# Sixteen picked tiles a body in place of twelve, and masked and kept stored feature by feature, in a message-passing layer on one core

## Chip, cores, metric

One NeuronCore of a Trainium2 chip runs the whole layer as one program. The metric is device microseconds of one execution; the kernel before takes 3713.1 us as the median of three runs (3711.42 to 3714.54).

## What is computed

A layer of a graph network on 12500 nodes of 64 features, with 400000 edges sorted by their target node and 16 features an edge, all in fp32:

```python
m_in = concatenate([x[src], x[dst], edge_attr], axis=-1)
h = silu(m_in @ W1 + b1)
messages = silu(h @ W2 + b2)
agg = segment_sum(messages, dst, num_segments=x.shape[0])
out = layernorm(x + silu(concatenate([x, agg], axis=-1) @ W3 + b3))
```

## The kernel before

**Windows.** The edges are cut into 390 windows of 1024 edges (8 tiles of 128 rows; a partition holds 8 edges that follow one another) and a rest of 5 tiles. As the targets are sorted, a window's edges belong to at most 48 nodes that follow one another. For each window `edge_in[:, v % 12, tile, :]` holds for every edge 48 columns that mark its target among the window's nodes, the 64 features of its source node, and its own 16 features: 128 columns in all. There are twelve such slots. The kernel looks at the data once and takes this path, or a general one that plays no part here.

**Source rows.** GpSimd fetches the source rows: one indirect DMA (line 489) for each tile, 128 rows of 256 bytes. It runs up to twelve windows ahead; `refill` waits until TensorE has transposed the window that held the slot before (s_in_T).

**Picked tiles.** In 12 of the 24 windows of a body the last tile is not fetched: TensorE picks its rows from `parts`, a copy of x in on-chip memory, as two parts whose sum is x. `find_rows` (line 794) splits the 128 node numbers into a key and a place on VectorE; `spread_keys` (1064) spreads the keys over the partitions with a matmul; `make_rows` (811) compares them with 7 x 128 keys; `pick_piece` (1072) multiplies the result with `parts`, 512 columns at a time. A tile has 13 pieces of two matmuls: seven of round 0 add up in one PSUM bank, six of round 1 in another. Each bank then holds 8 candidate rows of 64 features for every edge; `pick` (817) keeps the one that is meant, with a product for round 0 and a predicated copy for round 1, in `kept`; `place_rows` (829) sums `kept` over its 8 places and writes the 64 features into `edge_in`.

**A step.** Step u computes window u. TensorE (line 1105): transposes of window u + 1 into `in_ps` (1023); S, that is sum_messages of window u - 1 (1060); second layer of window u (1047); first layer of window u + 1 (1041, 1042). VectorE (885): add_messages of window u - 1 (792), bias (764), `prepare` of window u + 3 (746 to 750), and pair_messages (775 to 786). In a tile of 128 rows a partition's 8 edges lie in order, and at most two nodes are met in a partition: `every` sums all eight messages (775), `masked` keeps those of the second node (777), line 782 sums these, and line 786 takes the difference; S multiplies both sums with the marks of the targets. ScalarE copies `in_ps` to `in_T` (569), and applies silu after each layer (573, 577).

**Places.** A step has three places where work for the picks is put: after S, after the second layer, after the first. A body of 24 steps has 72 places, and piece p of a body's 12 x 13 = 156 is put at place p x 72 // 156. VectorE does its part in the same places, in `beside` (835): find_rows of the next tile where a tile begins (BEGUN), pick of round 0 where its seventh piece is (HALF), make_rows of the next tile one place later (KEYED), pick of round 1 and place_rows where the last piece is (ENDED). On VectorE the place after S is ahead of bias, the place after the second layer is between `prepare` and pair_messages, and the place after the first layer is behind pair_messages. The tiles go to the windows TARGET, three windows behind their last piece.

**Body and rest.** 16 bodies of 24 windows are followed by six windows and the rest, without picks. From the second body on, a lot of 768 finished nodes is taken through the last layer and the norm beside the windows (update, add_term, mean, squares, variance, normalise). SP loads the windows' node terms after each first layer, and the edges' numbers in chunks of 8 windows.

```python
def spot(piece):
    return piece * SPOTS // (PER_BODY * NP)
```

Of the kernel before, what the change touches and what calls it, by code (L numbers as in the profile page):

```python
# [23 lines left out]
def gnn_layer(nc, x, src, dst, edge_attr, W1, b1, W2, b2, W3, b3, out):  # L24
# [3 lines left out]
    P = 128  # L28
    N, H = x.shape
    E, D = edge_attr.shape  # L30
    T = 8
# [9 lines left out]
    OH, XS, EA = slice(0, WIN), slice(WIN, WIN + H), slice(WIN + H, P)  # L41
# [5 lines left out]
    C = HT * P  # L47
# [5 lines left out]
    S = 12  # L53
# [20 lines left out]

    PER_BODY = 12
    PICKED = T - 1
    PARTS = 2
    HB = C // H  # L80
    ROUNDS = 2
# [4 lines left out]
    NP = len(PIECES)  # L86
    assert P * PLACES * (1 << (SETS - 1).bit_length()) > NPAD and PER_BODY % 2 == 0
    AFTER_SUMS, AFTER_SECOND, AFTER_FIRST = range(3)
    SPOTS = 3 * B

    def spot(piece):
        return piece * SPOTS // (PER_BODY * NP)

    KEY_MASK = sum(P * PLACES << i for i in range((SETS - 1).bit_length())) + P - 1
    BEGUN = [spot(i * NP) for i in range(PER_BODY)]
    HALF = [spot(i * NP + sum(r == 0 for r, _ in PIECES) - 1) for i in range(PER_BODY)]
    ENDED = [spot(i * NP + NP - 1) for i in range(PER_BODY)]
    KEYED = [min(h + 1, e) for h, e in zip(HALF, ENDED)]
    TARGET = [e // 3 + 3 for e in ENDED]
    assert len(set(t % B for t in TARGET)) == PER_BODY and max(TARGET) < B + S  # L100
    FIRST_PICK, BODY_OF = min(TARGET), {t % B: i for i, t in enumerate(TARGET)}
# [20 lines left out]
    with ctx:  # L122
        def sb(name, shape, dt=F32):
            return ctx.enter_context(nc.sbuf_tensor(name, shape, dt))
# [4 lines left out]
        def sem(name):  # L129
            return ctx.enter_context(nc.semaphore(name))  # L130
# [6 lines left out]
        edge_in = sb("edge_in", [P, S, T, P])  # L137
# [42 lines left out]
        find = sb("find", [P, 2])  # L180
        key_diag = sb("key_diag", [P, P])
        hot_place = [sb("hot_place0", [P, 2, HB]), sb("hot_place1", [P, 2, HB], I32)]
        kept = sb("kept", [P, HB, H])
        rows_T = sb("rows_T", [P, 2, SETS, P], F32R)

        dst_rel = sb("dst_rel", [P, 2, T])
# [1 line left out]
        h_T = sb("h_T", [P, C])  # L188
        msg = sb("msg", [P, HT, 2, H])
        beyond = sb("beyond", [P, 4, T])  # L190
        masked = sb("masked", [P, C])
        every = sb("every", [P, H])
        pair = sb("pair", [P, 2, 2, H])

# [67 lines left out]
        s_picked = sem("rows_picked")  # L262
# [63 lines left out]
        def done(k, v):  # L326

            return k * B + (v + 1)
# [323 lines left out]
        def _(dve):  # L652
# [113 lines left out]
            def pair_messages(k, v, tail=False):  # L766

                dve.wait_ge(s_msg, done(k, v))
                if tail:
                    for tile in range(TT, T):  # L770
                        at = tile % HT * P + tile // HT * H
                        ins = nc.vector.memset(z2_ps[:, at:at + H], 0.0)
                    ins.then_inc(s_cut, 1)
                    dve.wait_ge(s_cut, 1)
                nc.vector.tensor_reduce(every[:, :], z2_ps[:, :].rearrange("p (k f) -> p f k", f=H),  # L775
                                        AX.X, ALU.add).then_inc(s_every, 1)
                nc.vector.tensor_mul(masked[:, :].rearrange("p (c a f) -> p c a f", a=2, f=H),  # L777
                                     z2_ps[:, :].rearrange("p (c a f) -> p c a f", a=2, f=H),
                                     beyond[:, v % 4, :].rearrange("p (a c) -> p c a", a=2).unsqueeze(3).to_broadcast([P, HT, 2, H])
                                     ).then_inc(s_masked, 1)  # L780
                dve.wait_ge(s_masked, done(k, v))
                nc.vector.tensor_reduce(pair[:, v % 2, 1, :], masked[:, :].rearrange("p (k f) -> p f k", f=H),  # L782
                                        AX.X, ALU.add).then_inc(s_other, 1)
                dve.wait_ge(s_every, done(k, v))
                dve.wait_ge(s_other, done(k, v))
                nc.vector.tensor_sub(pair[:, v % 2, 0, :], every[:, :], pair[:, v % 2, 1, :]).then_inc(s_pair, 1)  # L786
# [30 lines left out]
            def pick(k, i, r):  # L817
                n = k * PER_BODY + i
                dve.wait_ge(s_round, n * ROUNDS + (r + 1))
                rows = pick_ps[r][:, :].rearrange("p (k f) -> p k f", f=H)  # L820
                hot = hot_place[r][:, i % 2, :].unsqueeze(2).to_broadcast([P, HB, H])
                if r == 0:
                    nc.vector.tensor_mul(kept[:, :, :], rows, hot).then_inc(s_picked, 1)
                else:
                    dve.wait_ge(s_picked, n * ROUNDS + 1)
                    dve.nop(nofuse=True)
                    nc.vector.copy_predicated(kept[:, :, :], hot, rows).then_inc(s_picked, 1)

            def place_rows(k, i):
                n = k * PER_BODY + i  # L830
                dve.wait_ge(s_picked, n * ROUNDS + ROUNDS)
                nc.vector.tensor_reduce(edge_in[:, TARGET[i] % S, PICKED, XS], kept[:, :, :].rearrange("p k f -> p f k"),  # L832
                                        AX.X, ALU.add).then_inc(s_row, 1)

            def beside(k, u, place):
# [49 lines left out]
            def step(k, u, first=False, with_picks=True, with_lot=False):  # L885
                if with_lot and u == LOT_READ + 1:
                    dve.wait_ge(lots.read, k)
                if not (first and u == 0):
                    add_messages(k, u - 1)
                if with_picks:  # L890
                    beside(k, u, AFTER_SUMS)
                add_bias(k, u)
                at = u + LEAD
                if not (isinstance(k, int) and k * B + at > FULL):
                    prepare(k, at, tail=isinstance(k, int) and k * B + at == FULL)
                if with_picks:
                    beside(k, u, AFTER_SECOND)
                if with_lot and u == LOT_ZC:
                    add_term(lots, k - 1, LT)
                if with_lot and u == LOT_MEAN:  # L900
                    mean(lots, k - 1, LT, k * 16)
                if with_lot and u == LOT_SQ:
                    squares(lots, k - 1, LT)
                if with_lot and u == LOT_SQ + 1:
                    variance(lots, k - 1, LT)
                if with_lot and u == LOT_NORM:
                    normalise(lots, k - 1, LT)
                pair_messages(k, u)
                if with_picks:
                    beside(k, u, AFTER_FIRST)  # L910
# [9 lines left out]
            with dve.If(general == 0):  # L920
                for g in range(LEAD):
                    if g >= 2:
                        dve.wait_ge(s_oh, g - 1)
                    prepare(0, g)
                find_rows(0, 0)
                make_rows(0, 0)
                for u in range(B):
                    step(0, u, first=True)
                with dve.Fori(1, BODIES) as k:
                    for u in range(B):  # L930
                        step(k, u, with_lot=True)
                for u in range(FULL - BODIES * B):
                    step(BODIES, u, with_picks=False)
                add_messages(0, FULL - 1)
                add_bias(0, FULL)
                pair_messages(0, FULL, tail=True)
                add_messages(0, FULL)
                dve.wait_ge(s_added, NG)
                nc.vector.memset(done_mark[:, :], 0.0).then_inc(s_sums, 1)
                with dve.If(late == 1):  # L940
                    redo(LOTS)
# [46 lines left out]
        def _(pe):  # L988
# [10 lines left out]
            for n in range(len(BANKS) + 1):  # L999
                if n < len(BANKS):  # L1000
                    a, b = BANKS[n]
# [6 lines left out]
                if n:  # L1008
                    a, b = BANKS[n - 1]
# [62 lines left out]
            def pick_piece(k, i, piece):  # L1072

                n = k * PER_BODY + i
                r, c = PIECES[piece]
                a = c * PLACES + r * HB
                b = min(NT, a + HB)
                if piece == 0:
                    pe.wait_ge(s_rowsT, n + 1)
                done_with = (r, c + 1) not in PIECES  # L1080
                for j in range(PARTS):
                    last = nc.tensor.matmul(pick_ps[r][:, 0:(b - a) * H], rows_T[:, i % 2, c, :],  # L1082
                                            parts[:, j, a:b, :].rearrange("p k f -> p (k f)"),
                                            start=(c == 0 and j == 0), stop=(done_with and j == PARTS - 1))
                if done_with:
                    last.then_inc(s_round, 1)
# [108 lines left out]
```

## Time and profile before

| | us |
|---|---|
| runs of before, median of three | 3713.1 |
| profiled execution | 3709.1 |
| its span, first to last instruction | 3707.3 |
| TensorE busy | 2941.7 (79%), mean granted clock 0.889 |
| VectorE busy | 2570.7 (69%) |
| GpSimd busy | 2777.6 (75%) |
| ScalarE busy | 1081.2 (29%) |

In the rows below PE is TensorE, PEld its loads of weights, DVE VectorE, ACT ScalarE, POOL GpSimd, SP SyncE. L489 is line 489 of the kernel. "z_ps L1047" is the second layer and "z_ps L1041" the first. What stands after "idle before" or in square brackets is the time that the engine was idle ahead of the instruction, and what ended it; "issue" is time in which it waited for nothing that the profile shows. Busy matmuls overlap, so times from the start of one instruction to that of the next tell more than their durations.

### The profile page before, as it was taken

The page shows a single profiled execution, that of the slowest core. Times are in us where ns is not written, and L with a number is a line of the kernel's source. Part 1 is how long each engine was busy: PE and PEld are TensorE (multiplying, and loading weights), DVE is VectorE, ACT ScalarE, POOL GpSimd, SP SyncE. Part 2 cuts the span into 40 slices and gives each one's busy share as a digit, 9 for nine tenths or more (in the row PEclk, how much of TensorE's full clock was granted, in tenths as well). Part 3 has the DMA queues.
Part 4 walks back from the last instruction along what each step waited for, and adds up shares of the span by engine and source line. Part 5 has one row for each costly group of instructions (what it writes and reads, how often), then busy time and mean ns, then how long its engine had stood idle before and what let it go on. Part 6 is the DMA issues. An engine that isn't in the chain of part 4 may idle for free.

```text
span 3707.3 us, 51553 instructions
## 1 busy us (share of the span) xinstructions
PE 2941.7 (79%) x15108; PEld 2075.6 (56%) x15108; DVE 2570.7 (69%) x5725; ACT 1081.2 (29%) x1687; POOL 2777.6 (75%) x2943
## 2 busy tenths in 40 slices
PE   3898788788787788778787878888788888888875
PEld 2666555565555555555555555555555565555553
DVE  7787767667676666766666676666666667676674
ACT  1333323223232322323222232232323223232222
POOL 7777777777777777777777777777777777777774
PEclk9999888888989989998888898888888888888997
DMA  7121121112111121111211211121111211112111
GB/s 169 36 46 35 37 46 37 39 34 48 35 37 39 35 47 35 37 39 41 41 35 37 46 37 39 35 46 37 37 39 35 48 34 37 39 41 42 34 31 27
DMA packets 328736, 154.48 MB, mean 42 GB/s; under 512 B 215582, under 2 KB 281151, under 8 KB 328470
## 3 DMA queue, kind: packets, MB, share of 16 engines
q0 software_dynamic: 93856, 96.30, 12.5%
q1 hardware_dynamic: 232774, 54.48, 7.1%
q8 instruction: 145, 2.38, 0.3%
q14 instruction: 121, 0.99, 0.1%
q10 hardware_dynamic: 1840, 0.34, 0.1%
HBM read 141.26 MB, written 9.62 MB: 41 GB/s over the span
## 4 chain that ended last, share of the span: by engine, by line
POOL 67%; issue 22%; DVE 5%; PE 3%; DMA 1%; POOLq 1%; ACT 0%; DVEq 0%; ACTq 0%; SPq 0%
POOL edge_in L489 67%; PE pick_ps L1082 2%; DVE pair L782 1%; DMA node_terms<-h_T 1%; PE z_ps L1047 1%; DVE masked L777 1%; DVE every L775 1%; DVE z_ps L764 0%; PE in_ps L1023 0%; DVE rows_T L814 0%; DVE edge_in L750 0%; DMA edge_in<-in_x_dram,src_i 0%; PE agg_ps L1060 0%; POOLq L508 0%; DVE sums L696 0%
## 5 line engine op out<-in xcount | busy, mean ns | idle before, releaser
L489 POOL DMA_INDIRECT edge_in<-in_x_dram,src_i x2933 | 2776.5, 947 | 895.6 <-issue 891.2
L1082 PE MATMUL pick_ps<-parts,rows_T 128*128 128x512 f32 (+1 forms) x4992 | 1568.6, 444 | 0.0
L1082 PEld LDWEIGHTS pick_ps<-parts,rows_T 128*128 128x128 f32 x4992 | 956.5, 211 | 483.3 <-issue 311.6
L1023 PE MATMUL in_ps<-ident,edge_in 128*128 128x128 f32 x3128 | 509.4, 316 | 605.8 <-DMA edge_in<-in_x_dram,src_i 605.7
L1023 PEld LDWEIGHTS in_ps<-ident,edge_in 128*128 128x128 f32 x3128 | 409.4, 162 | 700.7 <-issue 554.1
L569 ACT COPY in_T<-in_ps 128x1024 f32<-128x1024 f32 x391 | 396.0, 1013 | 1181.9 <-PE in_ps L1023 1154.9
L577 ACT ACTIVATE z_ps<-z_ps,zero_col 128x512 f32<-128x512 f32 x391 | 258.8, 662 | 1161.2 <-DVE z_ps L764 1161.2
L764 DVE TENSOR_TENSOR z_ps<-z_ps,b_rep 128x512 f32<-128x512 f32 x391 | 271.6, 695 | 436.7 <-PE z_ps L1047 435.8
L1047 PEld LDWEIGHTS z_ps<-w_bd,h_T 128*128 128x128 f32 x3128 | 467.9, 221 | 28.1
L1047 PE MATMUL z_ps<-w_bd,h_T 128*128 128x128 f32 x3128 | 471.1, 300 | 0.0
L1041 PE MATMUL z_ps<-in_T,w_in 128*64 128x512 f32 x782 | 420.9, 620 | 1.2 <-ACT in_T L569 1.2
L1042 PE MATMUL z_ps<-in_T,w_in 128*64 128x512 f32 x782 | 421.0, 620 | 0.0
L782 DVE TENSOR_REDUCE pair<-masked 128x64 f32<-128x512 f32 x391 | 400.1, 1023 | 13.5
L792 DVE TENSOR_TENSOR sums<-sums,agg_ps 128x48 f32 x391 | 79.8, 204 | 391.8 <-PE agg_ps L1060 367.0
L814 DVE TENSOR_TENSOR rows_T<-pick_ps,key_of 128x896 fp32r<-128x896 f32 x193 | 210.6, 1091 | 182.2 <-PE pick_ps L1070 182.2
L573 ACT ACTIVATE h_T<-z_ps,b_col 128x512 f32<-128x512 f32 x391 | 269.2, 688 | 192.2 <-PE z_ps L1042 192.2
L775 DVE TENSOR_REDUCE every<-z_ps 128x64 f32<-128x512 f32 x391 | 265.9, 680 | 1.5 <-ACT z_ps L577 1.5
L777 DVE TENSOR_TENSOR masked<-z_ps,beyond 128x512 f32<-128x512 f32 x391 | 265.5, 679 | 0.0
L750 DVE TENSOR_TENSOR edge_in<-agg_ps,dst_rel 128x384 f32<-128x384 f32 x391 | 214.8, 549 | 0.0
L1060 PE MATMUL agg_ps<-edge_in,pair 128*64 128x48 f32 x1564 | 142.9, 267 | 84.2 <-DVE pair L786 84.2
L832 DVE TENSOR_REDUCE edge_in<-kept 128x64 f32<-128x512 f32 x192 | 197.9, 1031 | 6.6
L1060 PEld LDWEIGHTS agg_ps<-edge_in,pair 128*64 128x64 f32 x1564 | 89.6, 157 | 177.5 <-DVE pair L786 115.7
(101 smaller groups left out, 1534.9 us busy)
## 6 DMA issues: line engine op xcount, KB each, us to landing
edge_in<-in_x_dram,src_i POOLq DMA_INDIRECT x2933, 2.4
ea<-in_edge_attr_dram SPq DMA_DIRECT2D x48, 512.0 KB, 4.5
w_in<-node_terms SPq DMA_DIRECT2D x391, 12.0 KB
node_terms<-h_T SPq DMA_DIRECT2D x12, 256.0 KB, 2.3
node_terms<-lot_T SPq DMA_DIRECT2D x12, 256.0 KB, 2.3
y<-in_x_dram SPq DMA_DIRECT2D x15, 192.0 KB, 4.3
term<-node_terms SPq DMA_DIRECT2D x15, 192.0 KB, 5.6
out_dram<-y SPq DMA_DIRECT2D x15, 192.0 KB, 2.3
```

Source lines behind the costliest of these rows:

```text
L489: pool.indirect_dma_start(out=edge_in[:, to_slot, t, XS], out_offset=None, in_=x[:, :], in_offset=bass.IndirectOffsetOnAxis(ap=indices[:, ...
L569: nc.scalar.copy(in_T[:, :, :], in_ps[:, :, :]).then_inc(s_in_c, 1)
L573: nc.scalar.activation(h_T[:, :], z1_ps[:, :], ACT.Silu, bias=b1_col[:, :]).then_inc(s_h, 1)
L764: nc.vector.tensor_add(z2, z2, b2_rep[:, :].unsqueeze(1).to_broadcast([P, T, H])).then_inc(s_biased, 1)
L775: nc.vector.tensor_reduce(every[:, :], z2_ps[:, :].rearrange("p (k f) -> p f k", f=H), AX.X, ALU.add).then_inc(s_every, 1)
L777: nc.vector.tensor_mul(masked[:, :].rearrange("p (c a f) -> p c a f", a=2, f=H), z2_ps[:, :].rearrange("p (c a f) -> p c a f", a=2, f=H), ...
L782: nc.vector.tensor_reduce(pair[:, v % 2, 1, :], masked[:, :].rearrange("p (k f) -> p f k", f=H), AX.X, ALU.add).then_inc(s_other, 1)
L1023: last = nc.tensor.transpose(in_ps[:, t // HT, t % HT * P:(t % HT + 1) * P], edge_in[:, s, t, :], ident[:, :])
L1041: nc.tensor.matmul(z1_ps[0:H, :], w_in[:, v % NW, :], in_T[:, 0, :], start=True, stop=True)
L1042: nc.tensor.matmul(z1_ps[H:P, :], w_in[:, v % NW, :], in_T[:, 1, :], start=True, stop=True).then_inc(s_z1, 1)
L1047: last = nc.tensor.matmul(z2_ps[:, c * P:(c + 1) * P], h_T[:, c * P:(c + 1) * P], w2_bd[:, :], start=True, stop=True)
L1082: last = nc.tensor.matmul(pick_ps[r][:, 0:(b - a) * H], rows_T[:, i % 2, c, :], parts[:, j, a:b, :].rearrange("p k f -> p (k f)"), start=( ...
```

## The change

PER_BODY goes from 12 to 16, which sets the places of all pieces, the targets and the gathers left out anew. `masked` and `kept` are laid out as 64 features of 8 numbers each in place of 8 rows of 64 features, so that their sums read 512 numbers in order, and their writers write each row's 64 features eight numbers apart. TensorE waits on s_picked ahead of the first piece of round 1.

```diff
--- before.py
+++ after.py
@@ -74,7 +74,7 @@
 
 
 
-    PER_BODY = 12
+    PER_BODY = 16
     PICKED = T - 1
     PARTS = 2
     HB = C // H
@@ -180,7 +180,7 @@
         find = sb("find", [P, 2])
         key_diag = sb("key_diag", [P, P])
         hot_place = [sb("hot_place0", [P, 2, HB]), sb("hot_place1", [P, 2, HB], I32)]
-        kept = sb("kept", [P, HB, H])
+        kept = sb("kept", [P, H, HB])
         rows_T = sb("rows_T", [P, 2, SETS, P], F32R)
 
         dst_rel = sb("dst_rel", [P, 2, T])
@@ -188,7 +188,7 @@
         h_T = sb("h_T", [P, C])
         msg = sb("msg", [P, HT, 2, H])
         beyond = sb("beyond", [P, 4, T])
-        masked = sb("masked", [P, C])
+        masked = sb("masked", [P, H, T])
         every = sb("every", [P, H])
         pair = sb("pair", [P, 2, 2, H])
 
@@ -774,12 +774,12 @@
                     dve.wait_ge(s_cut, 1)
                 nc.vector.tensor_reduce(every[:, :], z2_ps[:, :].rearrange("p (k f) -> p f k", f=H),
                                         AX.X, ALU.add).then_inc(s_every, 1)
-                nc.vector.tensor_mul(masked[:, :].rearrange("p (c a f) -> p c a f", a=2, f=H),
+                nc.vector.tensor_mul(masked[:, :, :].rearrange("p f (c a) -> p c a f", a=2),
                                      z2_ps[:, :].rearrange("p (c a f) -> p c a f", a=2, f=H),
                                      beyond[:, v % 4, :].rearrange("p (a c) -> p c a", a=2).unsqueeze(3).to_broadcast([P, HT, 2, H])
                                      ).then_inc(s_masked, 1)
                 dve.wait_ge(s_masked, done(k, v))
-                nc.vector.tensor_reduce(pair[:, v % 2, 1, :], masked[:, :].rearrange("p (k f) -> p f k", f=H),
+                nc.vector.tensor_reduce(pair[:, v % 2, 1, :], masked[:, :, :],
                                         AX.X, ALU.add).then_inc(s_other, 1)
                 dve.wait_ge(s_every, done(k, v))
                 dve.wait_ge(s_other, done(k, v))
@@ -819,17 +819,18 @@
                 dve.wait_ge(s_round, n * ROUNDS + (r + 1))
                 rows = pick_ps[r][:, :].rearrange("p (k f) -> p k f", f=H)
                 hot = hot_place[r][:, i % 2, :].unsqueeze(2).to_broadcast([P, HB, H])
+                kept_rows = kept[:, :, :].rearrange("p f k -> p k f")
                 if r == 0:
-                    nc.vector.tensor_mul(kept[:, :, :], rows, hot).then_inc(s_picked, 1)
+                    nc.vector.tensor_mul(kept_rows, rows, hot).then_inc(s_picked, 1)
                 else:
                     dve.wait_ge(s_picked, n * ROUNDS + 1)
                     dve.nop(nofuse=True)
-                    nc.vector.copy_predicated(kept[:, :, :], hot, rows).then_inc(s_picked, 1)
+                    nc.vector.copy_predicated(kept_rows, hot, rows).then_inc(s_picked, 1)
 
             def place_rows(k, i):
                 n = k * PER_BODY + i
                 dve.wait_ge(s_picked, n * ROUNDS + ROUNDS)
-                nc.vector.tensor_reduce(edge_in[:, TARGET[i] % S, PICKED, XS], kept[:, :, :].rearrange("p k f -> p f k"),
+                nc.vector.tensor_reduce(edge_in[:, TARGET[i] % S, PICKED, XS], kept[:, :, :],
                                         AX.X, ALU.add).then_inc(s_row, 1)
 
             def beside(k, u, place):
@@ -1077,6 +1078,9 @@
                 b = min(NT, a + HB)
                 if piece == 0:
                     pe.wait_ge(s_rowsT, n + 1)
+                if (r, c) == (1, 0) and not (isinstance(k, int) and n == 0):
+
+                    pe.wait_ge(s_picked, n * ROUNDS)
                 done_with = (r, c + 1) not in PIECES
                 for j in range(PARTS):
                     last = nc.tensor.matmul(pick_ps[r][:, 0:(b - a) * H], rows_T[:, i % 2, c, :],
```

With 16 tiles a body has 208 pieces in its 72 places, mostly three to a place. The places repeat after nine, that is three windows, with two tiles. Counted from the first of them, tile 0 has BEGUN, HALF, KEYED, ENDED at 0, 2, 3, 4, and tile 1 at 4, 6, 7, 8.

## Rows read from the trace of the kernel before

**Rows 1.** The page, chain that ended last: shares by engine.

```profile
POOL 67%; issue 22%; DVE 5%; PE 3%; DMA 1%; POOLq 1%; ACT 0%; DVEq 0%; ACTq 0%; SPq 0%
```

**Rows 2.** Groups by line: shapes, count | busy us, mean ns | idle us before them, releasers.

```profile
L489 POOL DMA_INDIRECT edge_in<-in_x_dram,src_i x2933 | 2776.5, 947 | 895.6 <-issue 891.2 <-PE in_ps L1023 2.4 <-DMA src_i<-in_src_dram 2.0
...
L1023 PE MATMUL in_ps<-ident,edge_in 128*128 128x128 f32 x3128 | 509.4, 316 | 605.8 <-DMA edge_in<-in_x_dram,src_i 605.7
```

**Rows 3.** Stretch 154 to 210 us: busy by engine (count), clock, DMA share, GB/s.

```profile
154.00:210.00 56.00, 51.83 (x304) 36.43 (x304) 49.56 (x112) 20.27 (x33) 42.29 (x46) 1.00 0.20 40
```

**Rows 4.** Instructions in order of time, 154 to 164 us: start us, us, engine, line.

```profile
154.06 0.32 PE L1060 MATMUL agg_ps<-edge_in,pair 128*64 128x48 f32 x4 [0.78 <-DVE pair L786]
...
155.56 1.06 PE L1047 MATMUL z_ps<-w_bd,h_T 128*128 128x128 f32 x8
155.76 1.09 DVE L814 TENSOR_TENSOR rows_T<-pick_ps,key_of 128x896 fp32r<-128x896 f32 x1 [0.63 <-PE pick_ps L1070]
...
156.38 1.17 PE L1082 MATMUL pick_ps<-parts,rows_T 128*128 128x512 f32 x4
156.77 0.69 DVE L764 TENSOR_TENSOR z_ps<-z_ps,b_rep 128x512 f32<-128x512 f32 x1
...
157.48 0.64 PE L1041 MATMUL z_ps<-in_T,w_in 128*64 128x512 f32 x1
...
158.23 0.68 DVE L775 TENSOR_REDUCE every<-z_ps 128x64 f32<-128x512 f32 x1
...
158.49 1.19 PE L1082 MATMUL pick_ps<-parts,rows_T 128*128 128x512 f32 x4
...
158.83 0.68 DVE L777 TENSOR_TENSOR masked<-z_ps,beyond 128x512 f32<-128x512 f32 x1
...
159.52 1.03 PE L1023 MATMUL in_ps<-ident,edge_in 128*128 128x128 f32 x8
159.54 1.04 DVE L782 TENSOR_REDUCE pair<-masked 128x64 f32<-128x512 f32 x1
...
160.69 0.23 DVE L786 TENSOR_TENSOR pair<-every,pair 128x64 f32<-128x64 f32 x1
160.83 0.73 DVE L827 COPY_PREDICATED kept<-hot_place,pick_ps 128x512 f32<-128x512 int32 x1
...
160.97 0.32 PE L1060 MATMUL agg_ps<-edge_in,pair 128*64 128x48 f32 x4 [0.41 <-DVE pair L786]
...
161.22 1.66 PE L1082 MATMUL pick_ps<-parts,rows_T 128*128 128x512 f32 x6
...
161.60 1.07 DVE L832 TENSOR_REDUCE edge_in<-kept 128x64 f32<-128x512 f32 x1
...
162.69 0.15 DVE L801 TENSOR_SCALAR find_i<-src_i 128x1 int32<-128x1 int32 x1
162.71 1.05 PE L1047 MATMUL z_ps<-w_bd,h_T 128*128 128x128 f32 x8
...
163.80 0.70 DVE L764 TENSOR_TENSOR z_ps<-z_ps,b_rep 128x512 f32<-128x512 f32 x1
```

**Rows 5.** Instructions in order of time, the end of the run.

```profile
3683.34 0.33 PE L1060 MATMUL agg_ps<-edge_in,pair 128*64 128x48 f32 x4 [3.18 <-DVE pair L786]
...
3690.20 0.46 PE L1060 MATMUL agg_ps<-edge_in,pair 128*64 128x48 f32 x4 [4.53 <-DVE pair L786]
...
3699.82 0.69 DVE L863 TENSOR_REDUCE total<-y 128x8 f32<-128x512 f32 x1
```

**Rows 6.** Instructions in order of time, TensorE alone, 648 to 653 us.

```profile
648.02 1.06 PE L1023 MATMUL in_ps<-ident,edge_in 128*128 128x128 f32 x8 [2.21 <-DMA edge_in<-in_x_dram,src_i]
649.01 0.43 PE L1060 MATMUL agg_ps<-edge_in,pair 128*64 128x48 f32 x4
...
652.10 1.24 PE L1047 MATMUL z_ps<-w_bd,h_T 128*128 128x128 f32 x8
```

**Rows 7.** Stretch 649 to 652 us: busy by engine (count), clock, DMA share, GB/s.

```profile
649.00:652.00 3.00, 3.00 (x11) 2.42 (x11) 1.09 (x7) 1.21 (x2) 2.10 (x3) 0.51 0.13 27
```

## Prediction, made before the changed kernel was run

> **What bounds the kernel now.** I read the chain of waits first, then the groups by line, then a stretch by engine, and last the instructions in order of time. The chain lies 67% on POOL and 22% on issue [rows 1]: GpSimd sends one gather after another. Its 2933 gathers are busy for 2776.5 us and idle for 895.6 us before them [rows 2], so one costs (2776.5 + 895.6) / 2933 = 1.252 us, and hardly any of that idle time is a wait for another engine. A body of 24 windows has 24 x 8 - 12 = 180 gathers: 225.4 us, or 9.39 us a window. TensorE waits 605.7 us in all for gathered rows [rows 2].
>
> That is not the speed of the other engines. GpSimd starts long before the first window is computed, so at first the rows are all there, and from 154 to 210 us eight windows take 56 us: 7.0 us each, with TensorE busy for 51.83 us of them and its clock at 1.00 [rows 3]. I call this **the loop**. So there are two speeds, 9.39 us for the gathers and 7.0 us for the loop; the first decides as long as the second stays under it. The change lowers the first and raises the second.
>
> **The gathers.** Sixteen picked tiles in place of twelve remove 4 x 16 = 64 gathers: 64 x 1.252 = 80.1 us. If GpSimd still bounds the kernel, the span becomes 3707.3 - 80.1 = 3627.2 us. The profiled execution took 3709.1 us, 1.8 us more than its span, and the median of the runs shown lies 4.0 us above that; I add 5.8 us to every span below. This gives 3633.0 us.
>
> **The loop, now.** In rows 4 a window goes from one sum_messages (S, 154.06) to the next (160.97), and the steps that set its length are these: S to second layer 1.50 us (two pieces of a pick and the spread of the keys between), second layer to bias 1.21, bias to every 1.46 (prepare is in it), every to masked 0.60, masked to its sum 0.71, that sum to pair 1.15, pair to S 0.28: together 6.91 us. It is VectorE's work that closes the loop. VectorE's work for the picks costs little here: it stands right behind pair, or ahead of bias, where TensorE is busy anyway.
>
> **The loop, changed.** A tile has 13 pieces of two matmuls, laid over places (three in a window). Now a tile takes six places, two windows; then it takes 4.5, and two tiles take three windows, with three pieces in nearly every place. A third piece costs 1.66 - 1.19 = 0.47 us [rows 4], so S to second layer is 1.74 us, as at 160.97, and 1.97 with the keys. Two prices are open. First, what VectorE's sum of masked gets back when it reads in order: it takes 1.04 us, and a sum that reads 512 numbers in order takes 0.69 us [rows 4, 5], so I take 0.35 us off; the step from that sum to pair becomes 0.80. Second, w, what a product or masked copy loses when its 512 results are written eight words apart: no row has such a write. Its lower end is 0 (only the reads were at fault), and the nearest row is the strided read, 0.35 us. I take 0.35. As upper end I set twice that, 0.70 us, an estimate.
>
> The order in the three windows follows from the places:
> - Window A: TensorE has three pieces in each place. Its own work: 1.74 + 0.82 (second layer to pieces) + 1.57 (pieces, 1.10 + 0.47) + 1.01 (first layer) + 1.50 (pieces, 1.03 + 0.47) + 1.03 (transposes) = 7.67 us. VectorE's path: 1.74 + 1.09 + 1.46 + 0.60 + 0.71 + w + 0.80 + 0.28 = 6.68 + w. TensorE decides, 7.67.
> - Window B: BEGUN and ENDED of two tiles fall on the place after second layer, so VectorE does pick, place_rows and find_rows between prepare and every: 0.77 + w for the copy, 1.09 - 0.35 = 0.74 for the sum, 1.11 for the find [rows 4]. Path: 1.97 + 1.21 + 1.46 + 2.62 + w + 2.39 + w = 9.65 + 2w. TensorE's own work is 7.90, so it stands idle ahead of S for 1.75 + 2w.
> - Window C: make_rows lies between prepare and every, and needs the keys, which come behind three pieces. It starts 0.82 + 1.57 + 0.22 + 0.20 = 2.81 us after second layer and takes 1.01. Path: 1.74 + 2.81 + 1.01 + 2.39 + w = 7.95 + w, against 7.42 of TensorE.
>
> Together 25.27 + 3w for three windows, 8.42 + w each. The lots add to it in each body but the first: seven passes of VectorE, none over the 0.69 us of rows 5, of which some lie beside TensorE's work in a window A, and twelve matmuls of 64 columns, at most the 1.66 us of a place of six [rows 4]. I count 4.5 us a body, an estimate, 0.19 us a window: L = 8.61 + w.
>
> What a loop of L gives: S of window 7, the eighth of the run, is at 160.97 [rows 4], so S of window 0 is at 112 us; 383 windows of L follow, then seven without picks of about 5.6 us (S at 3683.34, then 3690.20; the last, with its cut tail, takes 6.9) and 17.1 us to the end [rows 5]: 112 + 383 L + 40.5 + 17.1 = 169.6 + 383 L. This equals 3627.2 at L = 9.03 and the 3707.3 of before at L = 9.24. So with w = 0.35, L = 8.96 and the loop would just keep up, were it not for the clock.
>
> **The clock.** In window B TensorE waits 1.75 + 0.70 = 2.45 us. After a wait of 2.21 us (at 648.02) the granted clock was 0.51 from 649 to 652 us, the lower of its two levels [rows 6, 7]: S to second layer took 652.10 - 649.01 = 3.09 us with the same six matmuls, in place of 1.74, and second layer 1.24 in place of 1.05 [rows 4, 6]. That is some 1.5 us, and here it falls into the path of window C, every three windows: 0.50 us a window. L = 9.46, and the span 169.6 + 383 x 9.46 = 3793 us. My forecast is 3793 + 5.8 = **3799 us**, slower by 2.3%; with the clock falling in half of the rounds it is 3703, with all of it and w = 0.45 it is 3837.
>
> The Trainium skill, "Vector Engine (DVE) Microarchitecture Reference", section 5.2, says that a write port keeps its rate only if words come in adjacent pairs, and that a destination stepping by 24 words took 2.50 ns an element in place of 1.05; for 512 elements w would be 0.74 us by it, an estimate, and L about 9.85. The strided read here lost 0.35 us / 512 = 0.68 ns an element [rows 4, 5]; no run here shows a write.
>
> **What costs nothing.** The new wait of TensorE on s_picked, ahead of the first piece of a second half: behind it stand the rest of the pieces and the next layer, but VectorE's copy that it waits for is issued ahead of a pair for which S waited already (tile 1), or right behind the pair of a window earlier (tile 0), some five us before TensorE gets there. If that cover went, it would cost up to a copy, 0.77 us in three windows. SP's loads wait for first layer and follow the loop; GpSimd's refills wait for transposes twelve windows back, and if the loop is the bound they stand and cost nothing.
>
> **Rivals.**
> - The loop keeps up and GpSimd stays the bound: 3633 us. This needs L under 9.03, so w near 0 (L = 8.61), or w = 0.35 and a clock that stays up. For it: reads, not writes, are all that the trace shows as slow; TensorE is busy for 93% in the loop at full clock [rows 3]. Against it: both open prices and the clock must fall on one side. Chance 0.34, the decisive side being one mechanism: the wait in window B stays under some 2 us.
> - The two speeds meet within 0.2% of before, L from 9.22 to 9.26: 0.06.
> - A lone word costs more to write than to read, w = 0.70: window B is 11.05, L = 9.31 by the path alone and 9.81 with the clock, a span of 169.6 + 383 x 9.81 = 3927 and 3933 us. Against it: the one strided row here loses half of that. Chance 0.20. It is the case towards which the section of the Trainium skill named above points.
> - The sums don't get faster, as it isn't the stride that slows them: 0.35 x 4 / 3 = 0.47 us a window more than at w = 0, L = 9.08, with the clock 9.58 and 3845 us. Against it: the sum from PSUM with the same stride takes 0.68 us [rows 4]. It lies in the forecast's range; 0.05.
>
> **The numbers.** The forecast holds 0.35, with a range of its own from 3720 to 3880. About 0.2%, 7 us, is what a measurement of this kernel can tell from no change. Slower: 0.35 + 0.20 + 0.05 = 0.60; faster 0.34; same 0.06. The range of 8 in 10 has to hold both signs: from 3628, just under the rival at 3633, to 3935, the end of w.
>
> **What the profile would show.** GpSimd: 2869 gathers. If I am right, its groups begin with waits for transposes, TensorE's wait for gathered rows is near nothing after the start, pair becomes TensorE's longest wait, with one of over 2 us in each three windows, and masked takes about 1.03 us with its sum at 0.69. If 0.68 us is written at the line of masked, w is 0 and the first rival holds. I am wrong too if find_rows and make_rows overlap with what they stand behind.

## The result and the profile after

The changed kernel takes 4127.6 us, against 3713.5 us: a ratio of 1.1114, interval 1.11 to 1.1127. The sign of the forecast was right, and the time lies far over its range, which ended at 3935.

The chain of waits has left GpSimd. Where it lay on POOL and issue [rows 1], it now runs through VectorE and TensorE in turn, and GpSimd, with 64 gathers fewer, waits 466.6 us for free slots. From the page after, the chain that ended last, by engine and then by line:

```profile
DVE 57%; PE 31%; issue 9%; DVEq 2%; DMA 1%; ACT 0%; ACTq 0%; SPq 0%
PE pick_ps L1086 20%; DVE kept L828 14%; DVE masked L777 9%; DVE pair L782 6%; DVE rows_T L814 6%; PE z_ps L1048 6%; DVE every L775 5%; DVE edge_in L750 3%; PE agg_ps L1061 2%; DVE z_ps L764 2%; DVE pair L786 2%; PE pick_ps L1071 1%; DVEq L735 1%; DVE dst_rel L746 1%; DVE key_diag L806 1%
```

The groups by line of the kernel after (count, then busy us and mean ns of one, then idle us before them); behind the diff, lines from 823 on are moved by one, those of the pieces of the picks by four:

```profile
L489 POOL DMA_INDIRECT edge_in<-in_x_dram,src_i x2869 | 2712.9, 946 | 1283.9 <-issue 815.2 <-PE in_ps L1024 466.6 <-DMA src_i<-in_src_dram 2.0
...
L828 DVE COPY_PREDICATED kept<-hot_place,pick_ps 128x512 f32<-128x512 int32 x256 | 601.7, 2351 | 0.0
...
L777 DVE TENSOR_TENSOR masked<-z_ps,beyond 128x512 f32<-128x512 f32 x391 | 424.6, 1086 | 0.0
...
L824 DVE TENSOR_TENSOR kept<-pick_ps,hot_place 128x512 f32<-128x512 f32 x256 | 284.6, 1112 | 116.1 <-PE pick_ps L1086 116.1
...
L782 DVE TENSOR_REDUCE pair<-masked 128x64 f32<-128x512 f32 x391 | 268.2, 686 | 13.5
...
L833 DVE TENSOR_REDUCE edge_in<-kept 128x64 f32<-128x512 f32 x256 | 175.6, 686 | 8.8
L1061 PE MATMUL agg_ps<-edge_in,pair 128*64 128x48 f32 x1564 | 138.1, 259 | 752.4 <-DVE pair L786 752.4
```

Both sums, those of `masked` and of `kept`, read in order now and take 0.686 us, where the trace of before had 1.04 and 1.07 [rows 4]. The two products, 0.68 us before (the line of `masked` in rows 4; that of `kept` has the same mean), take 1.09 and 1.11 us. The predicated copy, 0.73 us before [rows 4], takes 2.35 us. Most of the signs that the prediction named are there: 2869 gathers, `pair` as TensorE's longest wait (752.4 us), the sum at 0.69 us. The copy at 2.35 us is not among them.

Three windows of the kernel after, instructions in order of time, and the next one's start and end. S is "agg_ps L1061"; windows C, A, B and C of the prediction follow one another:

```profile
2007.15 0.32 PE L1061 MATMUL agg_ps<-edge_in,pair 128*64 128x48 f32 x4 [3.24 <-DVE pair L786]
...
2009.01 1.91 PE L1048 MATMUL z_ps<-w_bd,h_T 128*128 128x128 f32 x8
...
2016.49 0.22 DVE L786 TENSOR_TENSOR pair<-every,pair 128x64 f32<-128x64 f32 x1
2016.70 2.35 DVE L828 COPY_PREDICATED kept<-hot_place,pick_ps 128x512 f32<-128x512 int32 x1
...
2016.77 0.32 PE L1061 MATMUL agg_ps<-edge_in,pair 128*64 128x48 f32 x4 [0.83 <-DVE pair L786]
...
2018.51 1.05 PE L1048 MATMUL z_ps<-w_bd,h_T 128*128 128x128 f32 x8
2019.09 0.69 DVE L833 TENSOR_REDUCE edge_in<-kept 128x64 f32<-128x512 f32 x1
...
2021.05 0.69 DVE L764 TENSOR_TENSOR z_ps<-z_ps,b_rep 128x512 f32<-128x512 f32 x1
...
2025.33 0.32 PE L1061 MATMUL agg_ps<-edge_in,pair 128*64 128x48 f32 x4 [1.14 <-DVE pair L786]
...
2029.96 2.35 DVE L828 COPY_PREDICATED kept<-hot_place,pick_ps 128x512 f32<-128x512 int32 x1
...
2032.34 0.69 DVE L833 TENSOR_REDUCE edge_in<-kept 128x64 f32<-128x512 f32 x1
...
2033.75 0.68 DVE L775 TENSOR_REDUCE every<-z_ps 128x64 f32<-128x512 f32 x1
...
2036.52 0.46 PE L1061 MATMUL agg_ps<-edge_in,pair 128*64 128x48 f32 x4 [3.22 <-DVE pair L786]
...
2039.20 1.91 PE L1048 MATMUL z_ps<-w_bd,h_T 128*128 128x128 f32 x8
...
2047.22 0.32 PE L1061 MATMUL agg_ps<-edge_in,pair 128*64 128x48 f32 x4 [0.85 <-DVE pair L786]
```

Window B, from 2025.33, takes 11.19 us: the copy at 2029.96 stands ahead of `every`, and TensorE waits 3.22 us for pair. Window C, from 2007.15, takes 9.62 us: after a wait of 3.24 us second layer starts 1.86 us after S and lasts 1.91 us. The next window C, from 2036.52, takes 10.70 us: S itself lasts 0.46 us, and second layer starts 2.68 us behind it. The granted clock goes with these lengths, in the stretches by engine (the number ahead of the last two; 0.50 is the lower level, 1.2 of 2.4 GHz, and 1.00 the upper): in its first 5.7 us the shown window C has 0.70, the next one 0.50.

```profile
2008.00:2011.00 3.00, 3.00 (x14) 2.81 (x13) 1.14 (x2) 0.00 (x0) 2.09 (x4) 0.54 0.10 22
2018.00:2021.00 3.00, 3.00 (x19) 2.33 (x20) 2.58 (x9) 0.00 (x0) 2.39 (x3) 1.00 0.16 31
...
2007.10:2012.80 5.70, 5.65 (x26) 4.88 (x26) 2.91 (x6) 0.66 (x1) 4.40 (x5) 0.70 0.13 28
...
2036.50:2042.20 5.70, 5.68 (x22) 4.92 (x23) 2.32 (x6) 0.32 (x1) 4.30 (x5) 0.50 0.11 26
```

Window A, from 2016.77, takes 8.56 us where I had 7.67 for TensorE's own work: second layer is done at 2019.56, but the bias comes at 2021.05, since the copy of 2.35 us stands behind `pair` and pushes the rest of VectorE's queue back (its sum, then find_rows).

### The profile page after: what moved, and what is told of

Read it like the earlier page. It is cut to its first block, busy times and chain, and to the rows that moved or that the text cites. A ratio compares the mean times of both kernels' runs of the same rounds, so it can differ in the third digit from the quotient of the medians.

```text
span 4123.2 us, 56265 instructions
## 1 busy us (share of the span) xinstructions
PE 3280.2 (80%) x16900; PEld 2399.5 (58%) x16900; DVE 3269.1 (79%) x6365; ACT 1072.2 (26%) x1687; POOL 2714.0 (66%) x2879
## 3 DMA queue, kind: packets, MB, share of 16 engines
q14 instruction: 136, 1.11, 0.1%
HBM read 139.17 MB, written 9.62 MB: 36 GB/s over the span
## 4 chain that ended last, share of the span: by engine, by line
DVE 57%; PE 31%; issue 9%; DVEq 2%; DMA 1%; ACT 0%; ACTq 0%; SPq 0%
PE pick_ps L1086 20%; DVE kept L828 14%; DVE masked L777 9%; DVE pair L782 6%; DVE rows_T L814 6%; PE z_ps L1048 6%; DVE every L775 5%; DVE edge_in L750 3%; PE agg_ps L1061 2%; DVE z_ps L764 2%; DVE pair L786 2%; PE pick_ps L1071 1%; DVEq L735 1%; DVE dst_rel L746 1%; DVE key_diag L806 1%
## 5 line engine op out<-in xcount | busy, mean ns | idle before, releaser
L489 POOL DMA_INDIRECT edge_in<-in_x_dram,src_i x2869 | 2712.9, 946 | 1283.9 <-issue 815.2
L1086 PE MATMUL pick_ps<-parts,rows_T 128*128 128x512 f32 (+1 forms) x6656 | 1992.1, 438 | 0.0
L1086 PEld LDWEIGHTS pick_ps<-parts,rows_T 128*128 128x128 f32 x6656 | 1253.8, 212 | 554.4 <-issue 311.6
L1061 PE MATMUL agg_ps<-edge_in,pair 128*64 128x48 f32 x1564 | 138.1, 259 | 752.4 <-DVE pair L786 752.4
L828 DVE COPY_PREDICATED kept<-hot_place,pick_ps 128x512 f32<-128x512 int32 x256 | 601.7, 2351 | 0.0
L1061 PEld LDWEIGHTS agg_ps<-edge_in,pair 128*64 128x64 f32 x1564 | 86.2, 151 | 843.9 <-DVE pair L786 839.7
L1048 PE MATMUL z_ps<-w_bd,h_T 128*128 128x128 f32 x3128 | 519.5, 321 | 0.0
L814 DVE TENSOR_TENSOR rows_T<-pick_ps,key_of 128x896 fp32r<-128x896 f32 x257 | 280.5, 1091 | 237.3 <-PE pick_ps L1071 235.9
L777 DVE TENSOR_TENSOR masked<-z_ps,beyond 128x512 f32<-128x512 f32 x391 | 424.6, 1086 | 0.0
L1024 PE MATMUL in_ps<-ident,edge_in 128*128 128x128 f32 x3128 | 409.4, 273 | 16.8 <-issue 16.1
L824 DVE TENSOR_TENSOR kept<-pick_ps,hot_place 128x512 f32<-128x512 f32 x256 | 284.6, 1112 | 116.1 <-PE pick_ps L1086 116.1
L782 DVE TENSOR_REDUCE pair<-masked 128x64 f32<-128x512 f32 x391 | 268.2, 686 | 13.5
```

What stands on the lines that cost most here:

```text
L489: pool.indirect_dma_start(out=edge_in[:, to_slot, t, XS], out_offset=None, in_=x[:, :], in_offset=bass.IndirectOffsetOnAxis(ap=indices[:, ...
L777: nc.vector.tensor_mul(masked[:, :, :].rearrange("p f (c a) -> p c a f", a=2), z2_ps[:, :].rearrange("p (c a f) -> p c a f", a=2, f=H), be ...
L782: nc.vector.tensor_reduce(pair[:, v % 2, 1, :], masked[:, :, :], AX.X, ALU.add).then_inc(s_other, 1)
L814: nc.vector.tensor_tensor(rows_T[:, i % 2, :, :], pick_ps[0][:, 0:P].unsqueeze(1).to_broadcast([P, SETS, P]), key_of[:, :].unsqueeze(2).to ...
L828: nc.vector.copy_predicated(kept_rows, hot, rows).then_inc(s_picked, 1)
L1024: last = nc.tensor.transpose(in_ps[:, t // HT, t % HT * P:(t % HT + 1) * P], edge_in[:, s, t, :], ident[:, :])
```

## The experiments

The theory after this reading: the strided writes are the cause, the predicated copy above all, and it costs so much because in one window of three it lies between second layer and pair. The rivals: sixteen picks are too many for the loop in any layout; masked, written in every window, is what hurts; the new wait of TensorE; VectorE is simply too busy, wherever the work stands.

**The two halves of the change by themselves.** Sixteen tiles with both old layouts, and twelve tiles with both new ones.

```diff
 # count16_old_layout: the changed kernel with
-        kept = sb("kept", [P, H, HB])
+        kept = sb("kept", [P, HB, H])
-        masked = sb("masked", [P, H, T])
+        masked = sb("masked", [P, C])
 ... (and their writers and readers as before)
 # layout12: the changed kernel with
-    PER_BODY = 16
+    PER_BODY = 12
```

> Sixteen picked tiles and the new wait, with masked and kept laid out as before. Theory (the strided writes, the predicated copy above all, made the loop slow): masked and product back at 0.68 us, copy at 0.73, sums at 1.03; the three windows cost 7.67 + 10.35 + 8.30 us, 9.0 us a window with the lots if the clock stays up and 9.5 if it falls once in three windows: between 3630 (GpSimd bound) and 3800 us. Rival (sixteen picks are too many for the loop whatever the layout, through their pieces, rows_T or the new wait): within 2% of the changed kernel, 4050 us or more.

> Twelve picked tiles as before, with masked and kept in the new layout. Theory: the predicated copy costs 2.35 us here too, but with twelve tiles it stands right behind pair, where VectorE has some room; the loop is about 7.8 us a window with the lots, under the 9.39 us of the gathers: no change, 3700 to 3725 us. Rival (the layout is bad wherever it stands): 3790 us or more.

Sixteen tiles with the old layouts: 3663.7 us, ratio 0.986 (0.9844 to 0.9877), 1.4% less than before. Twelve with the new layouts: 3716.2 us, ratio 1.0005 (0.9995 to 1.0014), no change. So neither half is slow alone; only both together are, and the rival of too many picks falls, though 3663.7 us still lie 31 us over the 3633.0 that the gathers would allow. The copy of the second kernel is as dear as in the changed one, but its chain is on POOL as before. From its groups by line:

```profile
L828 DVE COPY_PREDICATED kept<-hot_place,pick_ps 128x512 f32<-128x512 int32 x192 | 447.2, 2329 | 2.3 <-PE pick_ps L1086 0.9
```

and its chain by engine:

```profile
POOL 66%; issue 22%; DVE 7%; PE 3%; DMA 2%; POOLq 1%; DVEq 0%; ACT 0%; ACTq 0%; SPq 0%
```

With twelve tiles the copies all stand behind `pair` (a tile's last piece falls on the place after first layer), and there is room: in the first body, where the rows are all there, the starts of S lie 8.0 us apart in the mean, against 7.0 before, and both are under the 9.39 us of the gathers. With sixteen tiles and the old layouts the starts of S already lie 9.16 us apart, against 176 x 1.252 / 24 = 9.18 for the gathers, so there is no room left.

**Which of the two layouts.** Sixteen tiles, one layout new and the other old (the edits are the halves of the first diff).

> Sixteen picked tiles, masked in the new layout, kept as before. Theory: the product loses 0.41 us and its sum gains 0.35 on the path of every window, so within 1.5% of the kernel with sixteen tiles and the old layout, 3630 to 3860 us. Rival (masked, which is written in every window, is the part that hurts): most of the way to the changed kernel, 4000 us or more.

> Sixteen picked tiles, kept in the new layout, masked as before. Theory: the copy at 2.35 us lies on VectorE's path ahead of pair in one window of three and delays the bias by 1.3 us in another; windows of 10.0 to 10.3 us, 4030 to 4150 us, about as slow as the changed kernel. Rival (masked is the part that hurts): 3850 us or less.

With masked new: 3697.9 us, ratio 0.9965 (0.9953 to 0.9978). With kept new: 4073.6 us, ratio 1.0965 (1.0947 to 1.0983). Against the 3663.7 of the old layouts the new `masked` costs 34 us, the new `kept` 410 us. So it is `kept` that hurts.

**The copy or its destination.** In the changed kernel a second product takes the place of the predicated copy, into a kept of 16 numbers a feature (so `hot_place[1]` holds floats); in another, kept holds pairs of features, so that writes come in pairs of words.

```diff
 # product16
+        kept = sb("kept", [P, H, ROUNDS * HB])
...
-                    nc.vector.copy_predicated(kept_rows, hot, rows).then_inc(s_picked, 1)
+                    nc.vector.tensor_mul(kept_rows, rows, hot).then_inc(s_picked, 1)
 # pairs16, masked as before
+        kept = sb("kept", [P, H // 2, HB, 2])
...
+                kept_rows = kept[:, :, :, :].rearrange("p h k t -> p k h t")
```

> The changed kernel with the predicated copy of round 1 replaced by a second product into a wider kept (16 numbers a feature, written 16 words apart), summed over 16. Theory (it is the predicated copy with its destination eight words apart that is dear, not any write so laid out): the second product takes 1.1 us in place of 2.35, the sum 1.2 in place of 0.69; some 0.7 us less in two windows of three, 0.47 us a window, 3900 to 4000 us. Rival (kept's layout is as dear for any second write): the second product takes 2 us or more and the time stays at 4100 us or goes over it.

> Sixteen picked tiles, masked as before, kept laid out so that two neighbouring features lie side by side, with the next place two words on: the writers write pairs of words 16 words apart, the sum reads lone words two apart. Theory (a write of lone words costs, a write of pairs doesn't): product 0.69 us, copy 0.73, and the sum between 0.69 and 1.07: 3630 to 3680 us, as with the old layout or a little less. Rival (the predicated copy is dear for any destination that isn't in one run): copy over 1.5 us, 3850 us or more.

From the groups by line of the first (the sum, then the products of rounds 0 and 1):

```profile
L833 DVE TENSOR_REDUCE edge_in<-kept 128x64 f32<-128x1024 f32 x256 | 312.3, 1220 | 8.8
...
L824 DVE TENSOR_TENSOR kept<-pick_ps,hot_place 128x512 f32<-128x512 f32 x256 | 265.4, 1037 | 101.3 <-PE pick_ps L1086 101.3
L828 DVE TENSOR_TENSOR kept<-pick_ps,hot_place 128x512 f32<-128x512 f32 x256 | 261.1, 1020 | 0.0
```

and of the second:

```profile
L828 DVE COPY_PREDICATED kept<-hot_place,pick_ps 128x512 f32<-128x512 int32 x256 | 332.9, 1300 | 0.0
...
L824 DVE TENSOR_TENSOR kept<-pick_ps,hot_place 128x512 f32<-128x512 f32 x256 | 176.1, 688 | 103.5 <-PE pick_ps L1086 103.5
L833 DVE TENSOR_REDUCE edge_in<-kept 128x64 f32<-128x512 f32 x256 | 175.7, 686 | 8.8
```

The first takes 3825.0 us (ratio 1.0312, 1.029 to 1.0334): 303 us less than the changed kernel, more than I expected, by one instruction that does the same work at 1.02 us in place of 2.35, though the sum grew to 1.22. So most of what `kept` costs is the predicated copy; the 127 us that this kernel still lies over the one with `masked` alone (3697.9) stand beside two products of 1.02 to 1.04 us and the longer sum. The second takes 3753.8 us (1.0107, 1.0089 to 1.0124), which neither side had: its product loses nothing, its sum nothing, but the copy still takes 1.30 us. So writing pairs frees a product of its loss, and the predicated copy only in part.

**Where it stands.** Every instruction of the changed kernel, with VectorE's work of the place after second layer put behind `pair`. In window B that is the copy with its sum and find_rows, in window C make_rows.

```diff
-                if with_picks:
-                    beside(k, u, AFTER_SECOND)
...
                 pair_messages(k, u)
                 if with_picks:
+                    beside(k, u, AFTER_SECOND)
                     beside(k, u, AFTER_FIRST)
```

> The changed kernel, every instruction as it is, but VectorE does the work of the place after the second layer behind pair, not ahead of it. Theory (the 2.35 us of the copy hurt because they lie on the path from second layer to pair): window B falls to TensorE's 7.9 us, windows A and C become 9.4 to 9.6 us, as the bias now waits for the copy and TensorE's new wait ahead of the second half costs about 1 us: some 9.2 us a window, 3650 to 3800 us. Rival (VectorE simply has too much to do, wherever it stands): 4050 us or more.

3703.0 us, ratio 0.9976 (0.9964 to 0.9987): 425 us less than the changed kernel with the same instructions at nearly the same durations, and 39 us over the old layouts. From the groups by line of this kernel, and one piece of it in order of time:

```profile
L828 DVE COPY_PREDICATED kept<-hot_place,pick_ps 128x512 f32<-128x512 int32 x256 | 595.7, 2327 | 0.0
```

```profile
2026.65 0.73 PE L1085 MATMUL pick_ps<-parts,rows_T 128*128 128x512 f32 x2 [0.74 <-DVE kept L828]
```

The copy is as slow as in the changed kernel, and only places have changed. Now TensorE does wait on s_picked ahead of the second half, 128 times and 110.2 us in all: the cover that hid this wait in the changed kernel is gone. What TensorE no longer does is wait over 3 us for `pair` in window B, and its mean granted clock is 0.973 in place of 0.906, so some of the 425 us is likely the clock's. As the whole work of the place was moved, and not with the old layouts too, how much of the 425 us is the copy's place and how much that of the other work is not shown.

**The new wait alone**, in the kernel of before.

```diff
+                if (r, c) == (1, 0) and not (isinstance(k, int) and n == 0):
+                    pe.wait_ge(s_picked, n * ROUNDS)
```

> The kernel of before with the new wait of TensorE on s_picked alone. Theory: it is always over when TensorE gets there: no change, 3706 to 3720 us. Rival (it holds TensorE up): over 3725 us.

3712.8 us, ratio 1.0001 (0.9991 to 1.001): nothing.

**A version that beats both.** A strided sum from PSUM had no loss before (the line of `every`, 0.68 us [rows 4]). So the masked product can go back over the messages in PSUM, once `every` is read, and nothing is written apart; `kept` stays as it was. Against the kernel of before, with the new wait beside it:

```diff
-    PER_BODY = 12
+    PER_BODY = 16
...
+                dve.wait_ge(s_every, done(k, v))
-                nc.vector.tensor_mul(masked[:, :].rearrange("p (c a f) -> p c a f", a=2, f=H),
+                nc.vector.tensor_mul(z2_ps[:, :].rearrange("p (c a f) -> p c a f", a=2, f=H),
...
-                nc.vector.tensor_reduce(pair[:, v % 2, 1, :], masked[:, :].rearrange("p (k f) -> p f k", f=H),
+                nc.vector.tensor_reduce(pair[:, v % 2, 1, :], z2_ps[:, :].rearrange("p (k f) -> p f k", f=H),
 # psum18 and psum20, in place of 16:
+    PER_BODY = 18
+    PER_BODY = 20
```

> Sixteen picked tiles, kept as before, and the masked product written back over the messages in PSUM, where the strided sum of every takes 0.68 us. Theory (VectorE's path ahead of pair bounds what is left): the sum of masked takes 0.68 in place of 1.03 us, 0.35 us less in two windows of three at least, and the loop falls under the 9.18 us of the gathers: 3628 to 3645 us, GpSimd the bound again. Rival (TensorE's own work bounds the loop with sixteen tiles): no change against the 3664 us of the old layout.

> As the one before, with eighteen picked tiles: 96 gathers fewer than the kernel of before, a bound of 3713 - 120 = 3593 us by GpSimd. Theory: the loop grows by 1/12 of a tile a window, some 0.6 us on TensorE and half of that on VectorE's path: 9.1 to 9.4 us a window and 3650 to 3770 us, slower than with sixteen. Rival (the loop has room): 3590 to 3610 us.

> As the kernel with eighteen tiles and the masked product in PSUM, with twenty: the gathers alone would allow 3713 - 160 = 3553 us. Theory (TensorE's own work, 8.4 us a window with eighteen at full clock, grows by 1/12 tile of 7.7 us to 9.0 us and bounds the loop with some waits): 3600 to 3760 us, slower than with eighteen. Rival (the loop still has room): 3550 to 3570 us.

With sixteen tiles 3633.0 us, ratio 0.9781 (0.9765 to 0.9798): the 3633.0 us of the prediction's term for the gathers. With eighteen 3591.7 us, ratio 0.9672 (0.9656 to 0.9688), again the time of the gathers alone, 3593; I had not expected this and had the growth of the loop too large. With twenty 3878.1 us (1.0457, 1.0426 to 1.0488): the loop bounds it, far above what I had. From the groups by line of the kernel with eighteen:

```profile
L488 POOL DMA_INDIRECT edge_in<-in_x_dram,src_i x2837 | 2690.2, 948 | 866.9 <-issue 834.7 <-PE in_ps L1023 30.2 <-DMA src_i<-in_src_dram 2.0
```

```profile
L782 DVE TENSOR_REDUCE pair<-z_ps 128x64 f32<-128x512 f32 x391 | 270.3, 691 | 13.5
```

GpSimd waits for free slots for 30.2 us only, and the sum from PSUM takes 0.69 us. In the kernel with twenty, 113 of TensorE's pieces wait for make_rows, up to 2.2 us each, and with eighteen no piece is shown waiting for it. One of these waits, in order of time:

```profile
2025.96 2.12 PE L1085 MATMUL pick_ps<-parts,rows_T 128*128 128x512 f32 x8 [1.75 <-DVE rows_T L813]
```

The waits add up to 212.5 us, and the kernel takes 286 us more than the one with eighteen; how much of this loss they are was not tried.

## Why the prediction was wrong in size

**The gathers: right.** Sixteen tiles give 2869 gathers, and where GpSimd is the bound the time is 3633.0 us, the number of the term. The two speeds hold too: with the old layouts the starts of S lie 9.16 us apart, a little over the 9.03 at which the prediction let the two meet, and the time is 3664.

**The sums: right.** I took 0.35 us off; they lost 0.34 (1.03 to 0.69).

**The term that failed is w**, "what a product or masked copy loses when its 512 results are written eight words apart". I gave one price to two kinds of instruction, 0.35 us from the strided read, with an end at twice that. For the products this was near: 1.09 - 0.68 = 0.41 and 1.11 - 0.68 = 0.43 us. For the predicated copy it was 2.35 - 0.73 = 1.62 us, over twice the upper end, so the range missed as well. The bounds should have been taken apart by kind of instruction: no row of before shows a predicated copy into anything but runs of 64 words.

**Window B** becomes, with the measured prices, 9.65 + 0.41 + 1.62 = 11.68 us; measured 11.19. With w = 0.35 I had 10.35. Nearly all of the 0.49 is a wrong reading of rows 4: the 1.11 us of the find reach to the bias at 163.80, which had to wait for second layer (162.71 + 1.05 = 163.76). From the sum to `every` I had 0.74 + 1.11 = 1.85 us, and it is 1.41 (2032.34 to 2033.75).

**Window A** failed by the cover. I held that VectorE's work behind pair is hidden by TensorE's; it is, up to some room, and a copy of 2.35 us exceeds it: the bias comes 4.28 us behind S, where I had 1.74 + 1.09 = 2.83, and the window takes 8.56 us in place of 7.67. It is the same mis-sized term: at 0.73 us, with the old layouts, window A takes 7.34.

**Window C and the clock: right in kind, and near by some luck.** 7.95 + 0.35 + 1.5 = 9.80 forecast, 9.62 and 10.70 measured in the two shown. After a wait of 3.38 us the clock once stays up (the window from 2630.89), and window C takes 8.02 us; the path of 7.95 + 0.41 = 8.36 was 0.34 too long. So the clock costs 1.6 us in the shorter of the two windows C and 2.7 in the longer, and errors of both signs met in the 9.80.

```profile
2630.89 0.32 PE L1061 MATMUL agg_ps<-edge_in,pair 128*64 128x48 f32 x4 [3.38 <-DVE pair L786]
...
2638.91 0.32 PE L1061 MATMUL agg_ps<-edge_in,pair 128*64 128x48 f32 x4 [0.86 <-DVE pair L786]
```

```profile
2630.80:2633.80 3.00, 2.91 (x21) 2.61 (x22) 1.65 (x4) 0.00 (x0) 2.09 (x4) 1.00 0.13 27
```

That the same wait may or may not bring the clock down shows also in the kernel with sixteen tiles and the old layouts. TensorE in order of time, twice a window B's end and the S after it:

```profile
1801.46 0.32 PE L1061 MATMUL agg_ps<-edge_in,pair 128*64 128x48 f32 x4 [2.07 <-DVE pair L786]
1803.57 1.91 PE L1048 MATMUL z_ps<-w_bd,h_T 128*128 128x128 f32 x8
1811.02 0.32 PE L1061 MATMUL agg_ps<-edge_in,pair 128*64 128x48 f32 x4 [0.77 <-DVE pair L786]
...
2024.38 0.32 PE L1061 MATMUL agg_ps<-edge_in,pair 128*64 128x48 f32 x4 [2.06 <-DVE pair L786]
2025.88 1.05 PE L1048 MATMUL z_ps<-w_bd,h_T 128*128 128x128 f32 x8
2032.31 0.32 PE L1061 MATMUL agg_ps<-edge_in,pair 128*64 128x48 f32 x4 [0.77 <-DVE pair L786]
```

After a wait of 2.07 us the window takes 9.56 us, after one of 2.06 us 7.93: 1.63 us for the clock, where I had 1.5. The granted clock of the same two stretches:

```profile
1802.00:1805.00 3.00, 3.00 (x13) 2.71 (x13) 0.90 (x2) 0.00 (x0) 2.08 (x4) 0.54 0.12 22
2025.00:2028.00 3.00, 3.00 (x20) 2.66 (x19) 1.83 (x6) 0.29 (x1) 2.09 (x3) 1.00 0.13 22
```

**The sum, and a term that it lacked.** By the formula of the prediction the span of 4123.2 us is L = (4123.2 - 169.6) / 383 = 10.32, against 9.46. The starts of S split the 0.86 us: 9.71 us a window over the first body, 10.36 behind it.

```profile
112.72 0.32 PE L1061 MATMUL agg_ps<-edge_in,pair 128*64 128x48 f32 x4
...
345.66 0.32 PE L1061 MATMUL agg_ps<-edge_in,pair 128*64 128x48 f32 x4 [1.41 <-DVE pair L786]
...
2084.03 0.20 DVE L792 TENSOR_TENSOR sums<-sums,agg_ps 128x48 f32 x1 [3.38 <-issue]
...
4064.19 0.32 PE L1061 MATMUL agg_ps<-edge_in,pair 128*64 128x48 f32 x4 [0.86 <-DVE pair L786]
```

The first body has no lot, so its forecast is 9.46 - 0.19 = 9.27, and 0.44 of the 0.86 us is there already: its windows B, A and C take 11.20, 8.19 and 9.61 us (medians), in place of 10.35, 7.67 and 9.80. The other 0.42 us come with the later bodies. Each of them takes 16.7 us more than at these three lengths, where I had counted 4.5 us for the lots: 5.6 us in the seven windows with work of a lot, 7.1 us in the three around the end of a body, 2.8 us in three windows C with the clock down for longer, and the rest spread over the others. The end of a body is a term that I put at nothing, as rows 3 and 4 lie in the first body and hold none; there VectorE stands idle for 3.38 us ahead of its first instruction of a body (at 2084.03), waiting for nothing that the profile shows. What it does in this time stays open.

**The rivals.** That the loop keeps up came true with the old layouts, nearly, and with `masked` in PSUM, fully; at sixteen tiles the layout decided against it. Its decisive side, a wait in window B under some 2 us, did not decide: with the old layouts the clock fell after 2.07 us and stayed up after 2.06. The rival of the dearer write had the right kind of cause for the copy, with too small a price (0.70 against 1.62), and too large a one for the products (0.41 to 0.43). The Trainium skill, "Vector Engine (DVE) Microarchitecture Reference", section 5.2, pointed towards it: its step of 24 words would have made w 0.74 us, an estimate; no run here has that step. The same section's rule that pairs of neighbouring words write at full rate agrees with the trace of the kernel with pairs, 0.688 us for its product. The predicated copy of the same kernel does not follow it: 1.30 us in place of 0.73.

**The new wait: right.** It cost nothing in the kernel of before by itself, and in the changed kernel no piece is shown waiting for `kept`. Where its cover went, behind `pair`, it cost 0.86 us a tile in every second tile, near the copy's 0.77 that I had set as its end.

## What to carry to other kernels

Price a new layout for each kind of instruction that touches it, the writers too: turning a strided read into a strided write saved 0.34 us on each sum and lost 0.4 us on each product and 1.6 us on a predicated copy. The place of work in its engine's queue decides what it costs: with the same slow copy, moving all the picks' work of one place behind the handover to TensorE (`pair`) brought 425 us, and left 39 us over the kernel with the old layouts. Look for the price of a loop's ends too: here the windows around the end of a body cost some 7 us a body, which the rows from inside the first body could not show. Before laying data out anew for a strided sum, see whether it can be summed where it already is; here PSUM gave the fast sum without any strided write.

## What the runs showed of the hardware that I had not expected

- A predicated copy of 512 numbers from PSUM takes 0.73 us into runs of 64 words, 1.30 us into pairs of words 16 words apart, and 2.35 us into words eight apart; a product takes 0.69, 0.69 and 1.11 us into the same three.
- Lone words 16 apart cost a product a little less than words eight apart: 1.02 to 1.04 us against 1.11.
- A sum that reads lone words two apart, eight at a time, loses nothing: 0.686 us, as in order; from words 64 apart it takes 1.03 us in SBUF, and 0.69 us in PSUM.
- An in-place product in PSUM takes 0.70 us, near the 0.68 of one into SBUF.
- The same wait of TensorE had different ends: after 3.38 us the granted clock stayed up once, after 3.22 to 3.24 us it was down for parts of different length, and window C took 8.02, 9.62 or 10.70 us.
